# Moving the copy of the edge rows, the clearing and the ranking in a graph attention kernel

### What does this kernel compute?

```python
# layer 1 (s, v: features of the sender; w: weights from an MLP on the edge embedding)
sh1 = sqrt(3) * edge_vectors / (norm(edge_vectors) + 1e-9)
m0 = (w[:,0]*s + w[:,3]*dot(v, sh1)/sqrt(3)) / sqrt(2)
m1 = (w[:,1]*s*sh1 + w[:,2]*v + w[:,4]*cross(v, sh1)/sqrt(2)) / sqrt(3)
agg0, agg1 = segment_sum(m0, receiver)/16, segment_sum(m1, receiver)/16
x = layernorm(x + x + linear(agg0, agg1))
# layer 2
scores = einsum('ehd,ehd->eh', q[dst], k[src] + (ef @ We + be)) * scale * edge_weight
attn = softmax of scores over each dst
x2 = x + alpha * (segment_sum(attn * v[src], dst) @ Wo + bo)
x = layernorm(x + x2 + beta * (gelu(layernorm(x2) @ W1 + b1) @ W2 + b2))
```

### What does the change do?

Tables: VectorE clears the codes and small tiles before the edge lists land; ScalarE squares the vectors, clears the sums (in place of GpSimd) and scales the weights; GpSimd builds the constants that TensorE needs first; the reciprocal stands inside the loop over code blocks, ahead of the wait for TensorE. The copy of the edge rows is cut in two: two thirds of its columns are issued by SyncE in the tables stage, behind its loads, and waited for there; a third is issued by ScalarE in the order stage and waited for there. The ranks are worked out from a count of nodes per partition and bin: TensorE adds up the 20 one-hot windows, and two small products give the nodes in larger bins and in earlier partitions, while a comparison of 20 by 20 windows orders the nodes of one partition. In the ready stage ScalarE clears the accumulator, and the sorting loop runs 0 times where the edges come sorted.

```diff
@@ tables @@
             sp.wait_ge(t_x, 32)
+            sp.dma_start(g.rows[EDGES_PAD + 0:EDGES_PAD + EARLY * P, :].rearrange("(p e) r -> p (e r)", p=P),
+                          bass.AP(g.ef_t.tensor, 0, [[EARLY * ROW, P], [1, EARLY * ROW]])).then_inc(t_x, 16)
+            sp.wait_ge(t_x, 48)
...
-            pool.memset(g.sums[:], 0.0).then_inc(t_const, 1)
...
+            act.wait_ge(t_vec, 16)
+            act.activation(vec2[:], vec[:], ACT.Square).then_inc(t_act, 1)
             act.wait_ge(t_len, 1)
             act.activation(length[:], length[:], ACT.Sqrt).then_inc(t_act, 1)
+            act.wait_ge(t_turn, 1)
+            act.activation(g.sums[:], zero[:].rearrange("p (a b) -> p a b", a=1).broadcast_to([P, HALVES + 3, D + 1]),
+                           ACT.Copy)
+            act.wait_ge(t_w, 16 * 2 * (2 + NPATH))
+            act.activation(g.w1[:], g.w1[:], ACT.Copy, scale=1.0 / float(np.sqrt(NB)))
...
+                act.activation(cols, cols, ACT.Copy, scale=float(out * scale))
...
+            dve.memset(zero[:], 0.0).then_inc(t_turn, 1)
+            dve.memset(g.codes[:], IDLE)
...
-            dve.tensor_copy(g.rec[:, :, 0], dst_i[:])
-            dve.wait_ge(t_vec, 16)
-            then(dve.tensor_tensor(vec2[:], vec[:], vec[:], ALU.mult))
+            dve.wait_ge(t_act, 1)
             dve.tensor_reduce(length[:], vec2[:], AX.X, ALU.add).then_inc(t_len, 1)
-            dve.memset(g.codes[:], IDLE)
...
+            dve.tensor_copy(g.rec[:, :, 0], dst_i[:])
             dve.wait_ge(t_pe, 2)
...
-            then(dve.tensor_scalar(chunks_f[:], g.unsorted[0:1, :], float(SORT_CHUNKS - 1), 1.0, ALU.mult, ALU.add))
+            then(dve.tensor_scalar(chunks_f[:], g.unsorted[0:1, :], float(SORT_CHUNKS), None, ALU.mult))
...
                 ins.then_inc(t_mem, 1)
+                dve.wait_ge(t_act, 2)
+                dve.tensor_scalar(longer[:], length[:], 1e-9, None, ALU.add).then_inc(t_code, 1)
+                dve.wait_ge(t_code, b * 5 + 1)
+                dve.reciprocal(inv_len[:], longer[:]).then_inc(t_code, 1)
                 dve.wait_ge(t_made, b + 1)
...
@@ messages @@
-            act.dma_start(g.rows[EDGES_PAD:, :].rearrange("(p e) r -> p (e r)", p=P),
-                          bass.AP(g.ef_t.tensor, 0, [[COLS * ROW, P], [1, COLS * ROW]])).then_inc(m_spare, 16)
...
-            act.wait_ge(m_spare, 16)
@@ order @@
+            act.dma_start(g.rows[EDGES_PAD + EARLY * P:EDGES_PAD + COLS * P, :].rearrange("(p e) r -> p (e r)", p=P),
+                          bass.AP(g.ef_t.tensor, 0, [[LATE * ROW, P], [1, LATE * ROW]])).then_inc(r_spare, 16)
...
+            act.wait_ge(r_spare, 16)
...
-            for k in range(5):
-                four = equal[:, 4 * k:4 * k + 4, :].rearrange("p a b -> p (a b)")
-                pe.matmul(ps_r[:, k, :], strict_b[:], four, start=True, stop=False, skip_group_check=True)
...
+            for w in range(WINDOWS):
+                mm = pe.matmul(ps_b[:, 0:BINS], ident_b[:], equal[:, w, :], start=(w == 0), stop=(w == WINDOWS - 1))
+            mm.then_inc(r_first, 1)
...
+            pe.wait_ge(r_bins, 3)
+            pe.matmul(ps_h[:, 0:P], bin_n[:], ones_b[:], start=True, stop=True).then_inc(r_first, 1)
+            pe.matmul(ps_r[:, 0:BINS], strict_b[:], bin_n[:], start=True, stop=False, skip_group_check=True)
             pe.wait_ge(r_bins, 4)
...
+            pe.matmul(ps_r[:, 0:BINS], hist[:], larger[:], start=False, stop=True,
+                      skip_group_check=True).then_inc(r_rank, 1)
...
-            then(dve.tensor_tensor(above[:], bins, mine, ALU.is_lt))
-            then(dve.tensor_reduce(above_f[:], above[:].rearrange("p w b -> p b w"), AX.X, ALU.add))
...
-            for w in range(1, WINDOWS - 1):
-                then(dve.tensor_tensor(ahead[:, w, :], ahead[:, w - 1, :], equal[:, w - 1, :], ALU.add))
...
+            then(dve.tensor_tensor(alike[:], this(bin_of[:]), other(bin_of[:]), ALU.is_equal))
...
+            then(dve.tensor_tensor(sooner[:], other(g.count512[:, 0:WINDOWS]), this(g.count512[:, 0:WINDOWS]), ALU.is_lt))
...
+            then(dve.tensor_tensor(alike[:], alike[:], sooner[:], ALU.mult))
+            then(dve.tensor_reduce(within[:], alike[:], AX.X, ALU.add))
...
-            then(dve.tensor_tensor(hit[:].rearrange("p w b -> p (w b)"), ps_r[:].rearrange("p a b -> p (a b)"),
-                                   equal[:].rearrange("p w b -> p (w b)"), ALU.mult))
+            then(dve.tensor_tensor(hit[:], equal[:], ps_r[:, 0:BINS].rearrange("p (a b) -> p a b", a=1).broadcast_to(
+                [P, WINDOWS, BINS]), ALU.mult))
             then(dve.tensor_reduce(rank_f[:], hit[:], AX.X, ALU.add))
+            then(dve.tensor_tensor(rank_f[:], rank_f[:], within[:], ALU.add))
@@ ready @@
-            chunks = sp.value_load(g.sort_chunks[0:1, 0:1], min_val=1, max_val=SORT_CHUNKS)
+            chunks = sp.value_load(g.sort_chunks[0:1, 0:1], min_val=0, max_val=SORT_CHUNKS)
...
-            pool.memset(g.acc[:], 0.0)
...
+            act.wait_ge(d_steps, 1)
+            act.activation(g.acc[:], zero[:].rearrange("p (a b) -> p a b", a=1).broadcast_to([P, WINDOWS + 2, D + HEADS]),
+                           ACT.Copy)
```

More of the change, by code:

```diff
@@ L49 @@
 EDGES_PAD = COLS * P
+LATE = COLS // 3
+EARLY = COLS - LATE
 NODES_PAD = WINDOWS * P
@@ L122, in stage_tables @@
         has = sb("has", [P, 2])
+        zero = sb("zero_t", [P, 1])
+        longer = sb("longer", [P, COLS])
         first = sb("first", [P, 2])
@@ L184, in _ @@
             pool.memset(g.w2[:], 0.0).then_inc(t_wz, 1)
+            pool.memset(g.ident[:], 0.0).then_inc(t_const, 1)
+            pool.memset(g.upper[:], 1.0).then_inc(t_const, 1)
+            pool.memset(g.ones[:], 1.0).then_inc(t_const, 1)
+            pool.wait_ge(t_const, 3)
+            pool.affine_select(out=g.ident[:], in_=g.ident[:], compare_op=ALU.not_equal, fill=1.0, base=0,
+                               pattern=[[-1, P]], channel_multiplier=1).then_inc(t_const, 1)
+            pool.affine_select(out=g.upper[:], in_=g.upper[:], compare_op=ALU.is_ge, fill=0.0, base=0,
+                               pattern=[[1, P]], channel_multiplier=-1).then_inc(t_const, 1)
+            pool.iota(first[:], [[P, 2]], base=0, channel_multiplier=1,
+                      allow_small_or_imprecise_dtypes=True).then_inc(t_const, 1)
             pool.iota(iota_step[:], [[1, TABLE]], base=0, channel_multiplier=0,
@@ L188, in _ @@
                       allow_small_or_imprecise_dtypes=True).then_inc(t_const, 1)
-            pool.iota(first[:], [[P, 2]], base=0, channel_multiplier=1,
-                      allow_small_or_imprecise_dtypes=True).then_inc(t_const, 1)
             pool.iota(g.node[:], [[P, WINDOWS]], base=0, channel_multiplier=1, allow_small_or_imprecise_dtypes=True)
             pool.iota(g.count512[:], [[1, 512]], base=0, channel_multiplier=0, allow_small_or_imprecise_dtypes=True)
-            pool.memset(g.ident[:], 0.0).then_inc(t_const, 1)
-            pool.memset(g.upper[:], 1.0).then_inc(t_const, 1)
-            pool.memset(g.ones[:], 1.0).then_inc(t_const, 1)
-            pool.memset(g.sums[:], 0.0).then_inc(t_const, 1)
             pool.memset(g.lin[:], 0.0).then_inc(t_const, 1)
-            pool.wait_ge(t_const, 8)
-            pool.affine_select(out=g.ident[:], in_=g.ident[:], compare_op=ALU.not_equal, fill=1.0, base=0,
-                               pattern=[[-1, P]], channel_multiplier=1).then_inc(t_const, 1)
-            pool.affine_select(out=g.upper[:], in_=g.upper[:], compare_op=ALU.is_ge, fill=0.0, base=0,
-                               pattern=[[1, P]], channel_multiplier=-1).then_inc(t_const, 1)
+            pool.wait_ge(t_const, 9)
             pool.dma_start(g.lin[0:64, 0, 0:64], g.lin_w0).then_inc(t_lin, 16)
@@ L212, in _ @@
         def _(act):
+            act.wait_ge(t_vec, 16)
+            act.activation(vec2[:], vec[:], ACT.Square).then_inc(t_act, 1)
             act.wait_ge(t_len, 1)
             act.activation(length[:], length[:], ACT.Sqrt).then_inc(t_act, 1)
+            act.wait_ge(t_turn, 1)
[3 more added lines that the diff above has]
+            act.activation(g.w1[:], g.w1[:], ACT.Copy, scale=1.0 / float(np.sqrt(NB)))
+            out = 1.0 / (np.sqrt(NH) * AVG_NEIGH * np.sqrt(MUL))
+            r2, r3 = 1.0 / np.sqrt(2.0), 1.0 / np.sqrt(3.0)
+            for path, scale in enumerate((r2, r3 * r2, r3, r3 * r2, r3)):
+                cols = g.w2[:, :, path * MUL:(path + 1) * MUL]
+                act.activation(cols, cols, ACT.Copy, scale=float(out * scale))
         @block.tensor
         def _(pe):
-            pe.wait_ge(t_const, 10)
-            pe.wait_ge(t_turn, 2)
+            pe.wait_ge(t_const, 5)
+            pe.wait_ge(t_turn, 3)
             pe.transpose(ps_t[:, 0, 0:128], win_hi[:, 0:128], g.ident[:])
@@ L224, in _ @@
             pe.transpose(ps_t[0:SUPERS - 128, 1, 128:256], win_lo[:, 128:SUPERS], g.ident[:]).then_inc(t_pe, 1)
-            pe.wait_ge(t_turn, 3)
```

(77 more changed lines are left out.)

### Where does the old version spend its time?

One profiled execution on the slowest core, in us unless ns is written; L12 is line 12 of the kernel. 1 busy time (PEld: TensorE's weight loads), 2 busy tenths in 40 slices (PEclk: granted clock), 3 DMA queues, 4 the chain that ended last, 5 costly groups with the idle time before them and its releaser, 6 DMA issues. The chain is left out here.

```text
span 2654.6 us, 42465 instructions
## 1 busy us (share of the span) xinstructions
PE 2087.9 (79%) x9798; PEld 1603.7 (60%) x9798; DVE 2236.3 (84%) x3529; ACT 1522.1 (57%) x4337; POOL 1647.5 (62%) x1837
## 2 busy tenths in 40 slices
PE   1599999999999999984993467677676777667667
PEld 0377777777777777762331355555565555556556
DVE  6488888888888888883655699999999999999994
ACT  0488888888877788851331345455454545545435
POOL 4366666666666666643222777777777777777750
PEclk8799999999999999986996788888888888878889
DMA  2522222222222222227995677777777777777750
GB/s 92 182 83 84 83 83 83 82 83 83 83 83 82 82 83 82 84 62 157 255 256 161 190 204 199 203 200 201 204 200 204 199 204 201 203 201 200 204 159 20
DMA packets 159528, 385.09 MB, mean 145 GB/s; under 512 B 48226, under 2 KB 63970, under 8 KB 159234
## 3 DMA queue, kind: packets, MB, share of 16 engines
q0 software_dynamic: 102352, 314.72, 41.7%
q1 hardware_dynamic: 56882, 58.72, 8.1%
q10 hardware_dynamic: 272, 11.42, 1.3%
HBM read 358.30 MB, written 38.11 MB: 149 GB/s over the span
## 5 line engine op out<-in xcount | busy, mean ns | idle before, releaser
L1455 POOL DMA_INDIRECT kv_e<-kv_rows,edge x768 | 727.0, 947 | 236.7 <-issue 229.7
L420 POOL DMA_INDIRECT feat<-in_x_rows,idx x668 | 674.5, 1010 | 237.9 <-issue 236.5
L452 ACT ACTIVATE vsh<-feat,rec_a 128x256 f32<-128x256 f32 x1980 | 807.4, 499 | 20.1 <-DMA feat<-in_x_rows,idx 20.1
L1614 PE MATMUL ps_sum<-kv_e,ident 128*128 128x264 f32 x1536 | 463.9, 467 | 312.2 <-DVE kv_e L1742 312.2
L1614 PEld LDWEIGHTS ps_sum<-kv_e,ident 128*128 128x128 f32 x1536 | 352.5, 235 | 412.0 <-DVE kv_e L1742 337.4
L499 PE MATMUL ps_a<-msg,hot 128*128 128x257 f32 x1312 | 408.3, 392 | 0.0
L501 PE MATMUL ps_a<-msg,hot 128*128 128x256 f32 x1312 | 390.0, 379 | 0.0
L503 PE MATMUL ps_a<-msg,hot 128*128 128x192 f32 x1312 | 319.8, 325 | 0.0
L501 PEld LDWEIGHTS ps_a<-msg,hot 128*128 128x128 f32 x1312 | 248.3, 189 | 36.0
L503 PEld LDWEIGHTS ps_a<-msg,hot 128*128 128x128 f32 x1312 | 248.5, 189 | 34.9
L499 PEld LDWEIGHTS ps_a<-msg,hot 128*128 128x128 f32 x1312 | 221.7, 189 | 63.4 <-issue 63.4
(11 more groups left out here) (412 smaller groups left out, 3374.8 us busy)
## 6 DMA issues: line engine op xcount, KB each, us to landing
ef<-in_ef_t SPq DMA_DIRECT2D x84, 256.0 KB, 4.5
kv_e<-kv_rows,edge POOLq DMA_INDIRECT x768, 3.7
rows_e<-in_ef_t ACTq DMA_DIRECT2D x1, 11152.0 KB, 40.7
rows_e<-rows SPq DMA_DIRECT2D x41, 272.0 KB, 3.1
feat<-in_x_rows,idx POOLq DMA_INDIRECT x668
kv_rows<-kv SPq DMA_DIRECT2D x20, 260.0 KB, 2.5
x<-x_rows SPq DMA_DIRECT2D x23, 128.0 KB, 3.4
xw<-in_x_rows SPq DMA_DIRECT2D x22, 128.0 KB, 2.7
```

Of the source, the lines that this page charges most:

```text
L420: pool.indirect_dma_start(out=feat[:, u, c, 0, :, :].rearrange("p a b -> p (a b)"), out_offset=None, in_=g.x_rows, in_offset=bass.Indirect ...
L452: ins = act.activation(vsh[:, u % TURN, c, j, :, :], feat[:, u % TURN, c, 0, :, :], ACT.Copy, scale=rec_a[:, u % 2, c, 1 + j:2 + j])
L1455: pool.indirect_dma_start(out=kv[:, u, s, :], out_offset=None, in_=g.kv_rows, in_offset=bass.IndirectOffsetOnAxis(ap=edge[:, u, s, DH + 1: ...
L1614: mm = pe.matmul(out, g.ident[:], kv[:, u, s, D:], start=(s == 0), stop=False, skip_group_check=True)
```

### How fast was the old version?

| what | value |
|---|---|
| median of 3 runs | 2657.49 us (2655.41 to 2660.57) |
| profiled execution, its own time / span | 2656.27 us / 2654.6 us |
| busy: TensorE matmul / VectorE / GpSimd / ScalarE | 79% / 84% / 62% / 57% |
| share of the 16 DMA engines, 60 to 80 us and 80 to 100 us | 1.00 and 0.83 |
| share of the 16 DMA engines, 1220 to 1240 us | 0.86 |
| copy of the edge rows: size, issue to landing | 11152.0 KB, 40.7 us |
| loads of the ready stage, issue to landing: q, w, b_o, b | 9.5, 10.2, 11.1, 8.1 us |
| first VectorE instruction of the messages, order, project, ready and attend stages | 54.84, 1176.28, 1207.61, 1423.96, 1453.68 us |

### Did it help?

Faster: a run takes 2.1% less time than it did.

The changed kernel takes 2601.07 us (median of 8 runs, 2600.29 to 2603.87) against 2657.57 us before: 56.5 us less, ratio 0.9788 (0.9777 to 0.9799). The forecast was 2599 us, between 2588 and 2614. The sum came out nearly right, but one of its four terms did not come at all, and the others were each somewhat larger than forecast.

A forecast was written before the change was run, and what follows sets the result against it. Four places ahead of stage barriers lie on the path, with VectorE bounding tables and TensorE each messages step. Gains of 15 + 27 + 7 + 11 = 60 us; predicted 2599 us, 2588 to 2614, chance of faster 0.96.

The forecast's parts named there:

- Messages, forecast 27 us: Messages stage: without the whole copy at its start, first gathers land near 65 us; TensorE bounds each step, 27 us gained.
- last of four gathers: Messages stage: four gathers issued from 57.1 to 61.9 us should land near 65 without the copy.
- Tables, forecast 15 us: Tables stage: VectorE would end near 37 us, the early copy sets the end near 39.5 instead of 54.8; 15 us gained.
- The weight scaling: Tables stage: scaling the weights leaves VectorE, taking 1.4 us off it.
- the early piece of the copy: Tables stage: two thirds (7.6 MB) issued near 11.5 us, takes about 27 us and ends the stage near 39.5.
- The cast: Tables stage: VectorE's 6.14 us cast, slow beside a 9.30 us GpSimd memset, should need about 1 us.
- Order, forecast 7 us: Ordering stage: comparison, 4.42 us reduction and 4.64 us running sum go, narrow matmuls and small vector work come; 7 us gained.
- The 20 narrow matmuls: Ordering stage: 20 narrow matmuls come in, about 4 us.
- The new small steps of VectorE: Ordering stage: 1.5 us of small vector work comes in.
- The late piece of the copy: Ordering stage: 3.8 MB of copy ends near 1190 us, under the vector chain.
- Ready, forecast 11 us: Preparation: sort pass skipped for sorted edges, ids' 4.9 us cast freed; weight loads near 1441.5 end it, not 1453; 11 us.
- The rival on the slow side: Early copy starves table loads, late copy hits projection, 41 us of copy return, ScalarE clearing adds waits: 2665 us; slower 0.02.

### Why was the prediction right, and where it was not?

The forecast was 2599 us, between 2588 and 2614, from four gains of 15, 27, 7 and 11 us, 60 in all (taken from 2657.5 us they give 2597.5, 1.5 below the figure stated). Measured were 2601.07 us.

The main cause of the 56.5 us gained is the place of one copy of 11.42 MB (11152.0 KB of 1024 bytes), worth 26 to 28 us; the rest is nearly all VectorE's shorter path in the tables and order stages, 25 us together. Issued at the start of the messages stage, it held back the first gathered rows, and the products that need them started 37.5 us into the stage; with the copy in two pieces elsewhere they start after 9.3 us. TensorE bounds every later step (busy for 198.6 of the 200 us from 200 to 400 us before, 198.5 after), so the stage became shorter by the same amount, 28.3 us. Putting the copy back alone raised the changed kernel from 2601.1 to 2627.8 us, and moving it alone took the kernel before from 2657.0 to 2631.1 us: nearly half of the gain, from both sides.

- **Messages, forecast 27 us.** Right in size and in mechanism: nothing later made up for the late start. The mechanism goes further than the forecast had it. Cutting the same copy in the same place into packets of 5.5 KB in place of 42 KB brought the first products to 14.3 us and the time to 2635.3 us. The engines were full in both cases (share 0.98 and 1.02 from 60 to 70 us). So most of the wait came from the way the copy was cut, and the reading is that small packets stood behind large ones on the same engines. The Trainium skill, DMA: Bandwidth & Descriptors, section Queues, rings and completion order, says that each engine takes turns between queues a whole packet at a time. Both traces agree with that (272 packets of 42 KB, first products at 37.5 us; 2064 packets, 14.3 us), if what the profile counts as a packet is what that section means. The forecast's last of four gathers is issued at 61.34 in the trace and not at 61.9, which changes nothing.
- **Tables, forecast 15 us, measured 16.2.** The forecast named the right steps of VectorE: the clearing of 3.05 us went under the first load, the squares (2.2) and the weight scaling to ScalarE, the cast from 6.14 to 0.77, the reciprocal of 4.25 under a wait. The weight scaling is put at 1.4 us, but its rows run only from 53.23 to 54.12, 0.9 us. One step was off without harm: the forecast let the early piece of the copy end the stage at 39.5 us. It was issued at 11.32 and landed in 25.5 us, and SyncE then waited 1.1 us more for the other engines; VectorE, which ended at 37.90, set the end.
- **The cast.** That it was slow because of GpSimd's memset was a guess of the forecast from two rows. With only the clearing moved to ScalarE the cast took 0.75 us and the time fell from 2657.0 to 2652.9 us. In the trace before, reductions and a two-input comparison took 0.83 us beside that same memset, and only the cast waited, to 18.90, when the memset had ended at 18.29. The Trainium skill, SBUF — State Buffer, section Who interferes with whom, says that casts and copies can take a port pair shared with GpSimd, one side blocking the other for a whole instruction, and that reductions do not. The trace agrees for these rows. The cast of the ids in the ready stage is the second case: 4.93 us beside a 4.94 us memset, 0.18 us once ScalarE did the clearing. (A reduction behind that cast shows 4.52 us and ends with it, and 0.28 us after the change; whether it was held itself or only queued behind the cast, the trace does not tell.) A third case is still there: the cast at 6.40 us in the kernel after, of the same shape and types as the first, takes 2.60 us beside an iota of GpSimd (2.68 us). It stands on the path that ends the tables stage; what it would give without the iota was not tried.
- **Order, forecast 7 us, measured 8.6.** A comparison, the reduction and the running sum (11.9 us of VectorE) went. The 20 narrow matmuls took 2.32 us where the forecast had about 4. The new small steps of VectorE are busy for 3.5 us where it had 1.5, but some of them run beside TensorE. The late piece of the copy landed in 14.1 us, at 1145.9, before VectorE's chain ended at 1150.5, as forecast.
- **Ready, forecast 11 us, measured -0.7.** This is the step that failed: "the sort pass ... is skipped when edges are sorted". By the kernel's formula the count became 0, and the old count was already 1; the body ran once in both kernels. So at count 0 the loop still ran its body (that its test stands behind the body is inferred), and the change of the count could win nothing. The trace after shows one whole pass, up to the scatter at 1394.73. With the loops removed the ready stage fell from 30.4 to 19.3 us and the time to 2591.4 us, so the size forecast for a skipped pass was right and only the skipping was not. The 4.7 us by which the cast of the ids became shorter were real and bought nothing: the pass waits for rows whose load is issued behind the weight loads, 15 us into the stage in either kernel.
- **Project, not forecast, 2.5 us.** The three profiled kernels with the new ranks spend 212.8 to 213.9 us there, and the four with the old ranks 216.4 to 219.3, wherever the copy stands. The difference lies at least in part at the stage's start: the reading back of the senders' numbers lands 8.5 to 9.5 us after issue and not 11.9 to 13.2, and ScalarE and VectorE wait for it. At that time the nodes' records are scattered to their ranks, and the new ranks order nodes with equally many edges differently; that this is the reason was not tried.
- **The rival on the slow side,** 2665 us because the two pieces starve the table loads and the projection and the clearing on ScalarE brings new waits, is ruled out: with the copy back in its old place the tables, order and project stages were less than 1 us shorter each, and nothing waited for the clearing.

So the total came this close partly by luck, because errors offset: 11.7 us too much in the ready stage against 1.2, 1.3, 1.6 and 2.5 too little in tables, messages, order and project.

### What carries over to other kernels?

A large copy that nobody needs soon belongs where the engines compute without gathers, and if it has to run beside small transfers, cut it into small packets: here that alone won 22 of the 26 to 28 us. Before counting on a loop of count 0, look whether it can skip its body at all, and look in the new trace for the lines that should have gone. While VectorE casts, clear large tiles on ScalarE and not on GpSimd, and sum the gain along the engine that ends each stage.

### What was not expected of the hardware?

- How a copy was cut into packets set how long gathers of 1 KB rows on another queue waited: first products at 37.5 us beside packets of 42 KB, at 14.3 us beside packets of 5.5 KB, while the copy itself went only from 40.7 to 47.1 us.
- A VectorE cast beside a GpSimd memset took 6.14 us and 0.75 without it; reductions beside the same memset took 0.83 to 0.84 us, as long as without it.
- A loop whose count was 0 by the kernel's formula still ran its body once: 11.1 us of the ready stage.
- 20 bf16 matmuls of 128 columns with their weight loads took 2.32 us at a granted clock of 0.50 (the lower level, 1.2 GHz), 0.12 us each.
